# The last pair's softmax denominators, moved ahead of its last two units of weighted values

## The diff under test

In the last round of the loop over units, the sum of `den` and the sum of unit 6 are issued before the weighted values of units 5 and 6. The matmuls are the same; no other engine's program changes.

```diff
-        def sum_last_probabilities(bank):
-
-            j = NP - 1
+        def sum_last_probabilities():
+
+            j, U = NP - 1, NU * NP - 1
+            bank = w_for(("den", j))
             pe.wait_ge(last_added, den_count(j, NU - 2))
             for t in range(2):
                 for h in range(2):
                     pe.matmul(bank[half_rows(h), 0:SQ], ones[:, 0:DH], den[:, j % 2, h, t * SQ:(t + 1) * SQ], start=(t == 0), stop=False,
                               skip_group_check=True)
-
-        def sum_last_unit(bank):
-            j, U = NP - 1, NU * NP - 1
             pe.wait_ge(exp_done, 2 * U + 2)
             for h in range(2):
                 last = pe.matmul(bank[half_rows(h), 0:SQ], ones[0:KLAST, 0:DH], probs[0:KLAST, U % RING, h, 0:SQ], start=False, stop=True,
@@
-                if u:
+                if (j, u) == (NP - 1, NU - 1):
+                    sum_last_probabilities()
+                    weighted_values(j, u - 1)
+                    weighted_values(j, u)
+                elif u:
                     weighted_values(j, u - 1)
@@
-        bank = w_for(("den", NP - 1))
-        sum_last_probabilities(bank)
-        weighted_values(NP - 1, NU - 1)
-        sum_last_unit(bank)
         project(NP - 1)
```

## What the kernel has to compute

```python
x = x + tanh(g_xattn[0]) * xattn(layernorm(x), ctx)   # 16 heads of 64, SQ=256 queries, SK=1601 keys
x = x + tanh(g_ffn[0])   * ffn(layernorm(x))          # 1 shared + 7 routed experts, top 2, hidden 352
# xattn
probs = softmax(q @ k.T / sqrt(64)); out = (probs @ v) @ Wo + bo
```

## The kernel as it stood

| what | value |
|---|---|
| time, median of 2 executions | 247.57 us (247.33 to 247.82) |
| time of the profiled execution | 247.94 us |
| its span on the slowest core, core 2 | 246.1 us |
| spans of cores 0 to 7 | 243.7, 244.3, 246.1, 244.0, 244.9, 245.6, 244.6, 245.8 us |
| busy share PE / VectorE / ScalarE | 94% / 70% / 53% |
| core 2, 203 to 205 us: PE busy | 0.40 of 2.00 us |
| core 2, granted TensorE clock, 206 to 207, 208 to 210, 211 to 216 us | 1.00, 0.50, 1.00 |
| core 4, granted TensorE clock, 206 to 216 us | 1.00 |
| core 2, granted TensorE clock, 218 to 242 us | 0.81 |

### One profiled run, no edit

The page is one execution under the profiler, slowest core; times in us unless marked ns, Lnnn a source line. Parts: engine busy times, 40 slices in busy tenths (PEclk is TensorE's granted clock), DMA queues, the critical chain, the costliest instruction groups (busy, mean ns, idle before and its releaser), DMA issues.

```text
span 246.1 us, 5401 instructions; the slowest of 8 cores (243.7 to 246.1 us)
## 1 busy us (share of the span) xinstructions
PE 231.5 (94%) x2034; PEld 176.6 (72%) x2034; DVE 172.0 (70%) x314; ACT 129.6 (53%) x264; POOL 123.9 (50%) x91
## 2 busy tenths in 40 slices
PE   5889899999989999999999999999999995999995
PEld 4667677667756777677678766766666665899994
DVE  2489655565676599779967995999572576199765
ACT  2454556465427655667456746655443530466652
POOL 5398057799682668376547746772796001000000
PEclk9999999999999999999999999999999998888887
DMA  6570000000060030303030311000000000000000
GB/s 126 197 176 3 1 3 0 4 0 3 1 172 7 0 90 0 91 0 91 4 88 3 88 36 56 0 3 0 3 0 4 0 3 0 0 3 1 3 0 21
DMA packets 9016, 7.87 MB, mean 32 GB/s; under 512 B 1478, under 2 KB 8224, under 8 KB 8992
## 3 DMA queue, kind: packets, MB, share of 16 engines
q1 hardware_dynamic: 8656, 7.39, 11.3%
q10 hardware_dynamic: 336, 0.14, 0.2%
HBM read 7.39 MB, written 0.13 MB: 31 GB/s over the span
## 4 chain that ended last, share of the span: by engine, by line
PE 84%; DVE 8%; issue 2%; DMA 2%; ACT 2%; ACTq 1%; DVEq 0%
PE PV L1021 20%; PE W L909 16%; PE R L1005 14%; PE R L999 9%; PE R L1163 6%; PE R L975 5%; DVE cmax L632 3%; DMA brow<-in_L_xattn_bk 2%; PE W L1057 2%; PE PV L1195 2%; PE PV L1068 2%; PE W L1195 1%; DVE mrow L645 1%; PE W L1163 1%; PE W L1032 1%
## 5 line engine op out<-in xcount | busy, mean ns | idle before, releaser
L483 ACT ACTIVATE probs<-R 128x512 f32<-128x512 f32 (+1 forms) x112 | 57.4, 563 | 69.7 <-PE R L1005 58.2
L632 DVE TENSOR_REDUCE cmax<-R 128x2 f32<-128x512 f32 (+1 forms) x112 | 65.2, 628 | 31.1 <-PE R L975 31.1
L396 POOL TENSOR_TENSOR den<-den,probs 128x1024 f32<-128x1024 f32 x28 | 67.4, 2408 | 25.5 <-ACT probs L483 24.9
L1021 PE MATMUL PV<-probs,vs 128*64 128x256 f32 (+1 forms) x416 | 57.2, 392 | 0.2 <-ACT o_raw L490 0.2
L1005 PE MATMUL R<-qT,kT 64*128 64x256 f32 (+1 forms) x624 | 45.7, 276 | 0.0
L1005 PEld LDWEIGHTS R<-qT,kT 64*128 64x128 f32 (+1 forms) x624 | 43.6, 181 | 2.1
L1021 PEld LDWEIGHTS PV<-probs,vs 128*64 128x64 f32 (+1 forms) x416 | 25.1, 136 | 17.7 <-ACT probs L483 5.8
L393 POOL TENSOR_TENSOR den<-probs 128x1024 f32<-128x1024 f32 x7 | 16.6, 2377 | 30.3 <-ACT probs L483 30.3
L909 PE MATMUL W<-ctxT,wk_s 128*128 128x512 f32 (+1 forms) x96 | 27.8, 399 | 0.4 <-DVE kT L625 0.4
L999 PE MATMUL R<-mrow,ones_r 64*128 64x512 f32 (+1 forms) x112 | 26.6, 471 | 0.0
L999 PEld LDWEIGHTS R<-mrow,ones_r 64*128 64x128 f32 (+1 forms) x112 | 10.0, 175 | 21.3 <-issue 9.8
(11 more groups left out here) (141 smaller groups left out, 260.0 us busy)
## 6 DMA issues: line engine op xcount, KB each, us to landing
w_raw<-in_L_ffn_routed_gate SPq DMA_DIRECT2D x7, 176.0 KB, 2.4
w_raw<-in_L_ffn_routed_up SPq DMA_DIRECT2D x7, 176.0 KB, 2.5
w_raw<-in_L_ffn_routed_down SPq DMA_DIRECT2D x14, 64.0 KB, 2.3
ctx_raw<-in_ctx SPq DMA_DIRECT2D x3, 256.0 KB, 5.3
wo<-in_L_xattn_Wo SPq DMA_DIRECT2D x2, 256.0 KB, 7.6
wq_raw<-in_L_xattn_Wq SPq DMA_DIRECT2D x1, 448.0 KB, 4.6
wk_raw<-in_L_xattn_Wk SPq DMA_DIRECT2D x1, 448.0 KB, 5.4
wv_raw<-in_L_xattn_Wv SPq DMA_DIRECT2D x1, 384.0 KB, 6.6
```

The source lines that it names most:

```text
L396: pool.tensor_tensor(den[:, j % 2], den[:, j % 2], probs[:, U % RING], ALU.add).then_inc(den_added, 1)
L483: act.activation(probs[0:n, U % RING, h, 0:m * SQ], r_bank(("S", j, u, h))[0:n, 0:m * SQ], ACT.Exp).then_inc(exp_done, 1)
L632: dve.tensor_reduce(cmax[:, j % 2, :, h, u], r_bank(("M", j, u, h)).rearrange("p (t k) -> p t k", t=QT)[:, :, 0:w], AX.X, ALU.max).then_in ...
L1021: last = pe.matmul(PV[half_rows(h), 0:SQ], vs[0:w, q % 2, t0 + i, 2 * (j % 2) + h, :], probs[0:w, U % RING, h, i * SQ:(i + 1) * SQ], start ...
```

## Timing with the edit

Run time went down by 0.93%.

| | before | after |
|---|---|---|
| median | 247.73 us (10 executions) | 245.71 us (11 executions) |
| lowest to highest | 246.74 to 248.03 us | 244.18 to 246.87 us |
| ratio | | 0.9907, 95% interval 0.9884 to 0.993 |
| profiled execution: time, span of the slowest core | 247.94 us, 246.1 us (core 2) | 246.0 us, 244.2 us (core 1) |

What follows compares the result with a forecast made beforehand. Where the change acts, one serial chain (denominators, reciprocal and product, projection) was taken to set the end. 247.57 - 0.6 (chain) - 1.3 (clock) = 245.67 us, stated as 245.8 us, 8 in 10 between 245.2 and 247.1 us.

Steps and rivals of the forecast that it cites:

- The clock, 1.3 us: From last projection to first expert matmul: with the 2.51 us TensorE hole split, the fall to 0.50 most likely goes, saving 1.3 us.
- The chain, 0.6 us: Before the last projection: weighted values of units 5 and 6 leave the reciprocal's path, so it starts 0.6 us earlier.
- The sums then run from about 201.4 to 202.8 us: TensorE's denominator sums, after waiting for the additions into den; reciprocal then starts at about 202.85 instead of 203.44 us.
- that wait: TensorE, ready at 200.65 us, waits about 0.7 us for VectorE's two additions into den, which end at 201.31 us.
- The experts keep their length: From first expert matmul to the end: 34.4 us, unchanged, because cores 2 and 4 both need that.
- The strongest other way: Clock falls later, over the experts' dense matmuls, costing 1.65 us there; 248.6 us if the transposes are slowed too.
- The projected split of the hole: TensorE's idle stretch before the last projection becomes about 0.7 and 1.05 us, with 2.8 us of matmuls between.

## Review

### Why the prediction was right, and where a step missed

Forecast were 245.8 us, in a range of 245.2 to 247.1 us, from 0.6 us on the chain (denominators on TensorE, reciprocal and product on VectorE, last projection on TensorE) and 1.3 us of clock; 245.71 us were measured. The main cause of the gain is the clock: 1.3 of the 2.0 us. That the sum came within 0.1 us is partly luck, as an overrated chain and a gain that had no term nearly cancel; timed again, the same kernel took 244.42 us against 247.48, below the range.

**The clock, 1.3 us: right.** The prediction said that the clock falls behind the idle stretch of TensorE ahead of the last projection (the hole), that this costs 1.3 us, and that matmuls in the hole most likely prevent it. Before, the hole was 2.51 us long, and on six of eight cores, the three slowest among them, its granted clock then fell from 1.00 to 0.50, that is from 2.4 to 1.2 GHz, for over 3 us. The 24 transposes that keep TensorE busy during the layer norm then took 4.45 instead of 2.78 us and held up the transposes of the normalised rows; from the last projection to the first expert matmul 5.75 us passed instead of 4.46. The change leaves idle stretches of 0.81 and 1.21 us, with the matmuls of the sums and of units 5 and 6 between them; no core in the profile fell there, and all took 4.45 to 4.47 us. Two runs show it without the change. The old order with 16 transposes of no use in the hole took 246.17 against 247.48 us, with the chain's length unchanged and 4.45 or 4.46 us to the experts on all cores. It also had fewer cores at the granted clock of 0.81 over the experts (2.5 of eight on average instead of 6.7), so its time alone doesn't show that all of the 1.3 us is this stretch; the traces show 1.3 us in the stretch on every core that fell. The old order with 12 instead of 24 transposes behind the hole still fell on four cores but reached the experts 0.6 to 1.1 us sooner there, so most of the price was paid through those transposes; it won nothing in all (247.56 against 247.29 us), because the experts of seven cores then ran at 0.50 for a while.

**The chain, 0.6 us: the right mechanism, mis-sized; it measured 0.43 us.** The step that failed is "The sums then run from about 201.4 to 202.8 us", with the reciprocal at 202.85 us. That is 1.45 us from the start of the sum of `den` to the reciprocal, and it measured 202.94 - 201.39 = 1.55 us. The trace before had nearly this figure: 203.44 - 201.49 = 1.95 us, of which unit 6 takes 0.43 us, leaves 1.52 us. The start was not early either: the sum of `den` started at 201.49 us before and starts at 201.39 us after, on a core that is 0.06 us ahead at the projection of pair 6. What is saved is the 0.43 us of unit 6 and nothing else. Unit 5's 1.01 us wins nothing here: in both kernels the sum of `den` starts 0.15 to 0.18 us after VectorE's last addition, and with only unit 6 moved and unit 5 still ahead of the denominators the chain was as short (5.55 us between the projections). The prediction saw that wait, at 0.7 us; it measured 0.81 us. The 0.43 us are read from the traces, and whole times don't set them apart from scatter: on the same chip, executions with one pair of cores at 0.81 took 244.88 to 246.27 us with the change (four) and 245.70 to 246.60 us with the old order and 16 transposes in the hole (six).

So the two units do different work. Unit 6 shortens the chain by 0.43 us. Unit 5 shortens the hole: with unit 6 alone moved it was 2.09 us, the clock fell on three cores in the profile, and the kernel took 246.84 against 247.48 us.

**"The experts keep their length": right for the slowest cores, wrong for the others.** On cores 0 and 1 they took 34.4 and 34.3 us as before, at a granted clock of 0.81. On the other six they ran at 1.00 and took 31.7 or 31.8 us. The prediction took the two cores that it compared, both at 0.81, for all that the experts can do. In most executions a pair still has 0.81 and sets the time, so the metric hides it; where none has, the time drops under the forecast range, to 244.18 and 244.31 us in the first timing and to 243.59 to 243.96 us in five of ten executions of the second. The prediction had no term for this, and 0.43 + 1.3 = 1.73 us leave about 0.3 us of the measured 2.0 us to it and to scatter, which were not told apart.

**The strongest other way**, a clock that falls to 0.50 later, over the experts, did not come with the change. It came in the old order with 12 transposes. The projected split of the hole, 0.7 and 1.05 us, was 0.81 and 1.21 us.

### What to carry to other kernels

Before a phase of dense matmuls, look for an idle stretch of TensorE and at the granted clock behind it; what stands in it can be worth three times what is saved on the chain, and even useless matmuls there may pay (here 1.3 us against 0.43). When work is moved off a serial chain, find what the instruction behind it really waited for: only the part that was not hidden under that wait is won. And filler sized for full clock stands on the path once the clock has fallen; making it smaller won nothing here, it was the hole that had to be filled.

### What the runs showed of the hardware that was not expected

The experts' clock. (A core counts as at 0.81 when its mean granted clock over the execution is under 0.985.) In the kernel before, at least four cores were at 0.81 in each of 30 executions, 6.7 of eight on average. With the change it was 1.8 in the first timing and 0.9 in the second (9 executions each), with the idle stretch before the last projection filled by 16 transposes in the old order 2.5, with unit 6 alone moved, where the fall to 0.50 stayed on some cores, 5.8. A core's experts take about 34.3 us at 0.81 and 31.7 us at 1.00. That fewer cores are at 0.81 where this stretch is shorter is seen in these numbers; why is not shown. Filling the second idle stretch of the changed kernel did not bring it down, and a long stretch does not always bring it: with 12 instead of 24 transposes in the old order the stretch was still 2.51 us and four cores fell to 0.50 behind it, but in the profile no core was at 0.81 from 218 to 236 us. It always came to both cores of a pair (0 and 1, 2 and 3, 4 and 5, 6 and 7). The executions with 12 transposes are not counted, as their stretches at 0.50 pull the mean clock down too.

The Trainium skill (TensorE: Matmul & The Clock Gate, Seeing it yourself) describes a peak-current limit that takes a whole die to 13/16 of its clock when a third core of it runs dense matmuls. The level agrees with the 0.81 of the traces. That the whole die goes does not: in the profile after, cores 0 and 1 had 0.81 and cores 2 and 3 of the same die 1.00 while all four ran the experts.

Transposes hold the clock. Sixteen of them in the idle stretch of the old order were enough to keep 1.00 on all eight cores, which without them fell on six, and the 24 behind it were followed by the return from 0.50 to 1.00 before the experts on every core that had fallen; behind 12, one of four fallen cores was back at 1.00 by then. The Trainium skill (TensorE: Matmul & The Clock Gate, Part 4: PE-mode transpose) says that a transpose doesn't count as a busy TensorE in the same way; for these transposes of 32-bit data, which the profile records as matmuls, the measurement says otherwise and decides.
